# A one-core graph layer: edge groups of 8 tiles in place of 10, 80 one-hot columns in place of 96, dense blocks of 256 nodes in place of 384

## The chip, the cores and the metric

The kernel runs on one core of a Trainium2 chip. The metric is device time in microseconds, from one launch, median of the runs shown. TensorE is called PE, VectorE DVE, ScalarE ACT, GpSimd POOL and SyncE SP, as in the profile.

## The reference, cut to what matters

There are 6250 nodes with 96 features and 106250 edges, sorted by their destination. Each edge has a source node, a destination node and 96 attributes of its own.

```
h    = relu(layernorm(x))                       # 6250 x 96
msg  = relu(h[src] + edge_attr)                 # 106250 x 96
aggr = segment_sum(msg, dst)                    # edges are sorted by dst
y    = relu((h + aggr) @ W1 + b1) @ W2 + b2
out  = x + h + relu(y)
```

## The kernel before, in words

**Nodes.** x is loaded as 16 blocks of 384 nodes and a tail of 106 (`BC`, `BN`, `NJ`). DVE and ACT normalise them into `hm`. SP stores h to an HBM table `h_rows` (L316 to L320), and loads it back as `table`, three bf16 parts of every row (`PARTS`), split by ACT and DVE (L478 to L486, L743 to L754). PE also transposes h, in steps of one block, and ACT copies each step into `sums`, 96 features by 6250 nodes (L490 to L499, L921 to L934).

**Edges.** The edges go in groups of `EG` = 10 tiles of 128 edges: 83 groups, and a tail of 10 edges. A group sits in one of `NS` = 4 sets of buffers. Nine tiles of a group get their source rows by an indirect DMA of 128 rows each, issued by POOL (`gather`, L384); the tenth is fetched by TensorE: DVE compares the node numbers with the group's 128 sources and makes one-hot columns (`choose_rows`, L675, two halves of `choose`, each free again when PE has read it), and PE multiplies 49 of them with `table` (`fetch_rows`, L938), 49 matmuls of 288 columns. The first 8 groups (`FG`) have no such tile: POOL gathers all ten. The first 4 of these gather from x itself and are normalised by DVE (`row_moments`, L656); all later gathers read `h_rows`.

**Order of one group.** DVE makes the one-hot columns `pick` that place each edge on one of `WIN` = 96 nodes from the group's first destination on (L694), makes `choose` for the next group, sums the three parts of PE's fetched rows (L703), waits for the attributes and for the last gather, adds sources to attributes (L726), and adds the previous group's result from PSUM into `sums` (`add_window`, L730). ACT takes the relu (L466). PE's order is the fetch for group g+1 and then the `window` of group g, one matmul a tile (each recorded as two instructions), `msg` against `pick` (L908). SP reloads `idx` of a set when the set's add is done, and `msg` when the set's window is done (`load_idx`, L269, `load_attr`, L281); each group's four transfers stand behind one another on SP's queue. POOL's program is a plain list: for each group, wait for its `idx`, then issue its gathers.

**Dense layers.** One block a round of 4 groups goes through W1 and W2, `LAG` = 5 rounds behind (`layer1`, `layer2`, `finish_block`); the last block and the tail come behind the last window (L1007 to L1013). Before the first of these rounds DVE adds h to all of x in one instruction (L798). The last group's add and relu go in two steps (`last_steps`). If a group's destinations span more than `WIN` nodes, or a block was done too early, a flag is set and a slow second pass runs (`is_outside`, `is_redo`).

**Lines of the rows.** L396 is POOL's gather from x, L386 that from `h_rows`, L272 the load of `idx`, L284 that of attributes, L471 ACT's square root for the first four groups' statistics, L721 the last group's add, L945 the fetch matmul, L917 the window matmul, L964 the W1 matmul.

Of the kernel before, what the change touches and what calls it, by code (L numbers as in the profile page):

```python
# [28 lines left out]
def gnn_kernel(nc, x, src, dst, edge_attr, W1, b1, W2, b2, out):  # L29
# [5 lines left out]
    EG = 10  # L35
# [3 lines left out]
    NG = E // GE  # L39
    TE = E - NG * GE  # L40
    assert 0 < TE <= P and NG <= P and TE <= EG
    WIN = 96
# [4 lines left out]
    assert 1 < PEELED < NS  # L47
# [3 lines left out]
    BC = 3  # L51
# [10 lines left out]
    LAG = 5  # L62
    EARLY = ROUNDS - LAG
    AJ = 2
    assert NM + P == P * (-(-N // P))
    assert 0 < NT <= P and NJ % 2 == 0 and EARLY < NJ
# [6 lines left out]
    last_steps = ((0, EG - 3), (EG - 3, EG))  # L73

    e_groups = edge_attr[0:NG * GE, :].rearrange("(g e) d -> g e d", e=GE)
# [4 lines left out]
    src_groups = src[0:NG * GE].rearrange("(g e) -> g e", e=GE)  # L80
    src_main = src_groups[:, 0:GPE].rearrange("g (p j) -> p g j", j=PG)
    src_last = src_groups[:, GPE:GE].rearrange("g (p o) -> p g o", o=1)
    dst_main = dst[0:NG * GE].rearrange("(g e) -> g e", e=GE)

    with ExitStack() as ctx:
# [174 lines left out]
        LT = 5  # L260
        LB = EG // LT
        hcopy_steps = NJ + 1
# [5 lines left out]
        def _(sp):  # L268
# [41 lines left out]
            sp.dma_start(t_msg[:, :], edge_attr[NG * GE:E, :]).then_inc(t_attr_in, 16)  # L310
# [36 lines left out]
            with sp.If(is_outside == 1):  # L347
                sp.wait_ge(out_ready, NJ + 1)
                with sp.Fori(1, NG + 1) as nth:
# [20 lines left out]
        def _(pool):  # L370
# [30 lines left out]
            pool.wait_ge(edges_in, 48)  # L401
# [12 lines left out]
            for s in range(PEELED):  # L414
                pool.wait_ge(idx_in[s], (ROUNDS + FR + 1) * 16)
                before = last_steps[0][1] if s == PEELED - 1 else PG
                gather(idx[s], hsrc[s], gathered[s], range(before))
                gather(idx[s], hsrc[s], last_gathered, range(before, PG))

            pool.wait_ge(bases_ready, 1)  # L420
            with pool.If(pool.value_load(outside[0:1, 0:1], min_val=0, max_val=1) == 1):
                with pool.Fori(2 * 16, (NG + 1) * 2 * 16, 2 * 16) as arrived:
                    pool.wait_ge(h_stored, 48)
                    pool.wait_ge(f_idx_in, arrived)
                    gather(idx[0], hsrc[0], f_gathered, range(EG))
                pool.wait_ge(f_summed, NG + 1)
# [7 lines left out]
        def _(act):  # L434
            act.dma_start(dst_row[:, :], dst_main).then_inc(edges_in, 16)
            act.dma_start(tail_src[:, :], src[NG * GE:E].rearrange("(e o) -> e o", o=1)).then_inc(edges_in, 16)
            act.dma_start(tail_dst[:, :], dst[NG * GE:E].rearrange("(o e) -> o e", o=1)).then_inc(edges_in, 16)
# [60 lines left out]
            act.wait_ge(h_tr, NJ + 1)  # L498
            nc.scalar.copy(sums[:, NM:N], tr_ps[NJ % 2][0:D, 0:NT]).then_inc(h_copied, 1)  # L499
# [62 lines left out]
        def _(dve):  # L562
# [60 lines left out]
            dve.wait_ge(edges_in, 48)  # L623
# [12 lines left out]

            for k in range(LB):
                dve.wait_ge(list_tr, k + 1)
                nc.vector.tensor_copy(relT[:, :, k * LT:(k + 1) * LT],
                                      tr_ps[k % 2][:, 0:LT * NG].rearrange("p (j g) -> p g j", j=LT)  # L640
                                      ).then_inc(list_copied, 1)
# [48 lines left out]
            def group(g, s, rnd, last=False):  # L690
# [7 lines left out]
                fetches = not isinstance(g, int) or g >= FG  # L698
                if not last and (not isinstance(g, int) or g + 1 >= FG):
                    choose_rows(g + 1, (s + 1) % NS, rnd + (s + 1) // NS)  # L700
# [12 lines left out]
                elif last:  # L713
                    for n, (j0, j1) in enumerate(last_steps):
                        if n:
                            add_window(g - 1, s - 1, rnd)
                            dve.wait_ge(last_gathered, 16 * (PG - j0))
# [99 lines left out]
            with dve.If(is_outside == 1):  # L817
# [13 lines left out]
                for k in range(LB):  # L831
                    dve.wait_ge(far_tr, k + 1)
                    nc.vector.tensor_copy(relT[:, :, k * LT:(k + 1) * LT],
                                          tr_ps[k % 2][:, 0:LT * NG].rearrange("p (j g) -> p g j", j=LT)
# [29 lines left out]
                with dve.Fori(1, NG + 1) as nth:  # L864
# [4 lines left out]
                    with dve.Fori(0, NB) as w:  # L869
                        add_block(nth, w, True)  # L870
                dve.wait_ge(f_attr_in, 32 * NG + 16)
                dve.wait_ge(f_gathered, 16 * EG * NG + 16)
# [18 lines left out]
        def _(pe):  # L891
# [6 lines left out]
            for k in range(LB):  # L898
                for t in range(LT):
                    last = nc.tensor.transpose(tr_ps[k % 2][:, t * NG:(t + 1) * NG], tile_of(rel_row, k * LT + t),  # L900
                                               ident[0:NG, 0:NG])
# [6 lines left out]
            def window(s, rnd, steps=((0, EG),)):  # L908
# [5 lines left out]
                for n, (j0, j1) in enumerate(steps):  # L914
                    pe.wait_ge(relu_done[s], rnd + 1 + n)
                    for j in range(j0, j1):
                        last = nc.tensor.matmul(win_ps[s % 2][0:D, 0:WIN], msg[s][:, j * D:(j + 1) * D],  # L917
                                                pick[s][:, j, :], start=(j == 0), stop=(j == EG - 1))
# [4 lines left out]
            for j in range(NJ):  # L923
                pe.wait_ge(h_done, 1 + j // (NJ // 2))
                if j >= 2:
                    pe.wait_ge(h_copied, j - 1)
                for t in range(BC):
                    last = nc.tensor.transpose(tr_ps[j % 2][0:D, t * P:(t + 1) * P], hm[:, j, t * D:(t + 1) * D],  # L928
                                               ident[:, :])
                last.then_inc(h_tr, 1)  # L930
                if j == NJ // 2:
                    window(0, FIRST)
            pe.wait_ge(h_copied, NJ - 1)
            nc.tensor.transpose(tr_ps[NJ % 2][0:D, 0:NT], ht[0:NT, :], ident[0:NT, 0:NT]).then_inc(h_tr, 1)  # L934
# [15 lines left out]
            def step(g, s, rnd):  # L950
                if not isinstance(g, int) or g + 1 >= FG:
# [50 lines left out]
            window(PEELED - 1, ROUNDS, last_steps)  # L1002
# [12 lines left out]
            with pe.If(is_outside == 1):  # L1015
                pe.wait_ge(far_rows, 1)
                for k in range(LB):
                    for t in range(LT):
                        last = nc.tensor.transpose(tr_ps[k % 2][:, t * NG:(t + 1) * NG], tile_of(far_row, k * LT + t),
                                                   ident[0:NG, 0:NG])  # L1020
# [3 lines left out]
                with pe.Fori(1, NG + 1) as nth:  # L1024
                    pe.wait_ge(far_rows, 1)
                    pe.wait_ge(f_relu, nth)
                    with pe.Fori(0, NB) as w:
# [5 lines left out]
                        last.then_inc(f_multiplied, 1)  # L1033
                pe.wait_ge(f_relu, NG + 1)
# [38 lines left out]
```

## Time and profile before

| | us |
|---|---|
| median of 3 runs (989.88, 992.98, 1068.16) | 992.98 |
| the profiled execution, its own time | 990.78 |
| its span, first to last instruction | 988.9 |
| busy: PE, DVE, POOL, ACT | 710.1, 591.3, 737.8, 129.2 |
| mean granted TensorE clock | 0.925 of full speed |

The page's busy time counts POOL's indirect DMAs for as long as POOL works on one; the gap of about 0.30 us between two of them stands as idle time "issue". The span leaves 1.9 us of the profiled execution outside. A timeline row gives the start and the duration, both in us, and in brackets the idle time of the engine before it.

### The profile page before, as it was taken

Reading aid. Unit: us, or ns where it says so; the run is one execution under the profiler, and the core shown is the slowest. Engines: PE = TensorE matmul, PEld = TensorE weight load, DVE = VectorE, ACT = ScalarE, POOL = GpSimd, SP = SyncE. Lnnn points to the kernel's source line nnn. Section 1 sums busy time; section 2 is a strip of 40 time slices with the busy share of each in tenths; the row PEclk is TensorE's granted clock in tenths of the full one; section 3 lists DMA queues with packets and bytes.
Section 4 is the critical chain, followed back from the end, with each engine's and each line's share of the span. In section 5 each row is a group of like instructions: output and inputs, shape, how many; then the busy total and the mean of one; then the engine's idle time right before and its main releaser. Section 6 shows DMA issues by size and latency. Waiting matters only on the chain.

```text
span 988.9 us, 15351 instructions
## 1 busy us (share of the span) xinstructions
PE 710.1 (72%) x5531; PEld 566.3 (57%) x5531; DVE 591.3 (60%) x835; ACT 129.2 (13%) x147; POOL 737.8 (75%) x766
## 2 busy tenths in 40 slices
PE   0064387767778887878868788878787778878784
PEld 0044366656556665666656666666666666656663
DVE  0968665566666556665566655666556665566652
ACT  3343200010001011110111010110101110101101
POOL 5777877777877777777777777777777777777773
PEclk9995789998989999999999999999999999999997
DMA  4643533333334433434333443334443344334321
GB/s 134 193 133 77 151 88 90 85 84 87 90 71 90 107 91 85 93 84 111 85 91 86 94 109 85 91 85 95 97 96 84 92 89 109 91 83 92 87 67 31
DMA packets 79592, 93.60 MB, mean 95 GB/s; under 512 B 40789, under 2 KB 56533, under 8 KB 79320
## 3 DMA queue, kind: packets, MB, share of 16 engines
q0 software_dynamic: 24192, 37.16, 20.1%
q1 hardware_dynamic: 55278, 55.82, 18.5%
q10 hardware_dynamic: 106, 0.43, 0.1%
q8 instruction: 8, 0.13, 0.1%
q14 instruction: 8, 0.07, 0.0%
HBM read 88.52 MB, written 4.81 MB: 94 GB/s over the span
## 4 chain that ended last, share of the span: by engine, by line
POOL 67%; issue 23%; DVE 3%; DMA 3%; PE 2%; ACT 1%; POOLq 1%; SPq 0%; DVEq 0%
POOL hsrc L386 67%; DMA xm<-x 2%; DVE stats L607 1%; PE win_ps L917 1%; ACT sums L492 0%; PE tr_ps L928 0%; DVE hm L598 0%; DVE hm L596 0%; DMA hsrc<-h_rows,idx 0%; DMA idx<-src 0%; SPq L272 0%; POOLq L409 0%; SPq L274 0%; DVE e_stats L660 0%; PE tr_ps L900 0%
## 5 line engine op out<-in xcount | busy, mean ns | idle before, releaser
L386 POOL DMA_INDIRECT hsrc<-h_rows,idx x715 | 692.9, 969 | 219.6 <-issue 217.3
L945 PE MATMUL row_ps<-table,choose 128*128 128x288 bf16 x3675 | 481.9, 293 | 41.2 <-DVE choose L686 41.1
L945 PEld LDWEIGHTS row_ps<-table,choose 128*128 128x128 bf16 x3675 | 363.4, 100 | 148.9 <-DVE choose L686 44.2
L917 PE MATMUL win_ps<-pick,msg 128*96 128x96 f32 x1660 | 190.7, 281 | 152.4 <-ACT msg L466 146.6
L726 DVE TENSOR_TENSOR msg<-msg,hsrc 128x960 f32<-128x960 f32 x78 | 90.8, 1165 | 327.9 <-DMA hsrc<-h_rows,idx 327.9
L917 PEld LDWEIGHTS win_ps<-pick,msg 128*96 128x96 f32 x1660 | 179.5, 193 | 178.0 <-issue 176.8
L686 DVE TENSOR_TENSOR choose<-col_ids,const_ps 128x3200 bf16<-128x3200 bf16 (+1 forms) x150 | 261.5, 1784 | 4.5 <-DVE const_ps L681 0.2
L466 ACT ACTIVATE msg<-msg 128x960 f32<-128x960 f32 x82 | 82.2, 1003 | 781.6 <-DVE msg L726 772.5
L694 DVE TENSOR_TENSOR pick<-const_ps,relT 128x960 f32<-128x960 f32 x83 | 95.3, 1148 | 0.9 <-issue 0.5
L396 POOL DMA_INDIRECT hsrc<-x,idx x40 | 42.7, 1066 | 18.2 <-issue 11.9
L900 PE MATMUL tr_ps<-ident,rel_row 83*128 83x83 f32 x10 | 1.6, 348 | 50.2 <-DVE span L634 50.2
L964 PE MATMUL tr_ps<-sums,w 96*96 (+1 forms) x32 | 19.8, 704 | 22.8 <-DVE sums L740 22.8
L703 DVE TENSOR_REDUCE hsrc<-row_ps 128x96 f32<-128x288 f32 x75 | 33.8, 451 | 0.0
L900 PEld LDWEIGHTS tr_ps<-ident,rel_row 83*128 83x128 f32 x10 | 1.4, 223 | 50.2 <-issue 50.2
L740 DVE TENSOR_TENSOR sums<-sums,win_ps 96x96 f32 x83 | 20.2, 243 | 5.0 <-PE win_ps L917 4.9
L607 DVE BATCH_NORM_STATS2 stats<-xm 128x6 f32<-128x96 f32 x48 | 7.8, 242 | 24.2 <-DMA xm<-x 24.2
L678 DVE TENSOR_SCALAR src_off<-src_all,row 128x128 bf16<-128x128 int32 x75 | 21.1, 282 | 0.0
L964 PEld LDWEIGHTS tr_ps<-sums,w 96*96 96x96 f32 x32 | 3.9, 161 | 27.6 <-issue 26.9
L681 DVE COPY const_ps<-src_off 128x64 int32<-128x64 int32 x75 | 17.1, 228 | 2.6
L928 PE MATMUL tr_ps<-ident,hm 128*96 128x128 f32 x48 | 9.7, 343 | 7.3 <-ACT sums L492 6.9
L928 PEld LDWEIGHTS tr_ps<-ident,hm 128*96 128x96 f32 x48 | 6.2, 157 | 10.5 <-issue 9.9
L971 PE MATMUL y_ps<-w2b,act 97*128 97x96 f32 x90 | 12.1, 270 | 0.0
(107 smaller groups left out, 142.0 us busy)
## 6 DMA issues: line engine op xcount, KB each, us to landing
msg<-edge_attr SPq DMA_DIRECT2D x83, 432.0 KB
hsrc<-h_rows,idx POOLq DMA_INDIRECT x715, 2.4
src_all<-src SPq DMA_DIRECT2D x75, 64.0 KB, 3.0
msg<-edge_attr SPq DMA_DIRECT2D x83, 48.0 KB
xm<-x SPq DMA_DIRECT2D x2, 1152.0 KB, 23.2
h_rows<-hm SPq DMA_DIRECT2D x2, 1152.0 KB, 4.7
out<-hm SPq DMA_DIRECT2D x16, 144.0 KB
idx<-src SPq DMA_DIRECT2D x83, 4.5 KB
```

Source lines behind the costliest of these rows:

```text
L386: nc.gpsimd.indirect_dma_start(out=hsrc_s[:, j * D:(j + 1) * D], out_offset=None, in_=h_rows, in_offset=bass.IndirectOffsetOnAxis(ap=idx_s ...
L396: nc.gpsimd.indirect_dma_start(out=hsrc[s][:, j * D:(j + 1) * D], out_offset=None, in_=x, in_offset=bass.IndirectOffsetOnAxis(ap=idx[s][:, ...
L466: nc.scalar.activation(msg[s][:, :], msg[s][:, :], ACT.Relu).then_inc(relu_done[s], 1)
L678: nc.vector.tensor_scalar(src_off[:, :], src_all[s][:, :], row0[:, 0:1], None, ALU.subtract).then_inc(src_off_ready, 1)
L686: nc.vector.tensor_tensor(choose[:, k0:k1, :], col_ids[:, k0:k1, :], src_ps.unsqueeze(1).broadcast_to([P, k1 - k0, P]), ALU.is_equal).then ...
L694: nc.vector.tensor_tensor(pick[s][:, :, :], node_ps.unsqueeze(1).broadcast_to([P, EG, WIN]), relT[:, bass.ds(g, 1), :].rearrange("p g j -> ...
L703: nc.vector.tensor_reduce(hsrc[s][:, PG * D:EG * D], row_ps[s % 2][:, 0:PARTS * D].rearrange("p (c d) -> p d c", c=PARTS), AX.X, ALU.add). ...
L726: nc.vector.tensor_tensor(msg[s][:, :], msg[s][:, :], hsrc[s][:, :], ALU.add).then_inc(summed[s], 1)
L740: nc.vector.tensor_tensor(sums[:, bass.ds(first, WIN)], sums[:, bass.ds(first, WIN)], win_ps[s % 2][0:D, 0:WIN], ALU.add).then_inc(added[s ...
L917: last = nc.tensor.matmul(win_ps[s % 2][0:D, 0:WIN], msg[s][:, j * D:(j + 1) * D], pick[s][:, j, :], start=(j == 0), stop=(j == EG - 1))
L945: last = nc.tensor.matmul(row_ps[s % 2][:, 0:PARTS * D], choose[:, k, :], table[:, k, :, :].rearrange("p c d -> p (c d)"), start=(k == 0), ...
L964: nc.tensor.matmul(tr_ps[k][0:D, 0:BN], w1[:, :], blocks[:, bass.ds(j, 1), :, :].rearrange("f j t p -> f (j t) p"), start=True, stop=True) ...
```

## The change

Groups have 8 tiles, seven gathered and one fetched by PE. 106250 edges make 103 such groups; the 778 edges left make a last group of 6 tiles, all gathered (`RT`, `load_part`), and a tail of 10 edges. `pick` and the windows have 80 columns. Blocks have 256 nodes: 24 of them and the same tail of 106 nodes; the dense layers follow `LAG` = 3 rounds behind, in 25 rounds of 4 groups. PE's transposes of h are done two blocks (512 columns) at a step. The loads of the destination list on ACT's queue become six in place of three. The fallback code is changed in the same way and is left out here.

```diff
-    EG = 10
+    EG = 8
-    NG = E // GE
-    TE = E - NG * GE
-    WIN = 96
+    NF = E // GE
+    E0 = NF * GE
+    RT = (E - E0) // P
+    E1 = E0 + RT * P
+    TE = E - E1
+    NG = NF + 1
+    WIN = 80
-    BC = 3
+    BC = 2
-    LAG = 5
+    LAG = 3
-    AJ = 2
+    AJ = 3
-    last_steps = ((0, EG - 3), (EG - 3, EG))
+    last_steps = ((0, RT - 3), (RT - 3, RT))
...
+            def load_part(s, rnd):
+                sp.wait_ge(summed[s], rnd)
+                sp.dma_start(idx[s][:, 0:RT], src_part).then_inc(idx_in[s], 16)
+                sp.wait_ge(multiplied[s], rnd)
+                for j0, j1 in last_steps:
+                    sp.dma_start(msg[s][:, j0 * D:j1 * D], e_part[:, j0 * D:j1 * D]).then_inc(attr_in[s], 16)
...
-            for s in range(PEELED):
+            for s in range(PEELED - 1):
                 load_group(ROUNDS * NS + s, s, ROUNDS)
+            load_part(PEELED - 1, ROUNDS)
...
             for s in range(PEELED):
                 pool.wait_ge(idx_in[s], (ROUNDS + FR + 1) * 16)
-                before = last_steps[0][1] if s == PEELED - 1 else PG
-                gather(idx[s], hsrc[s], gathered[s], range(before))
-                gather(idx[s], hsrc[s], last_gathered, range(before, PG))
+                if s < PEELED - 1:
+                    gather(idx[s], hsrc[s], gathered[s], range(PG))
+            gather(idx[PEELED - 1], hsrc[PEELED - 1], gathered[PEELED - 1], range(*last_steps[0]))
+            gather(idx[PEELED - 1], hsrc[PEELED - 1], last_gathered, range(*last_steps[1]))
...
-            act.dma_start(dst_row[:, :], dst_main).then_inc(edges_in, 16)
+            act.dma_start(dst_row[0:NF, :], dst_main).then_inc(edges_in, 16)
...
+            part_row = dst_row[NF:NG, 0:GPE].rearrange("g (p j) -> g p j", j=PG)
+            act.dma_start(part_row[:, :, 0:RT], dst_part).then_inc(edges_in, 16)
+            act.dma_start(part_row[:, :, RT:PG], dst_part[:, :, 0:PG - RT],
+                          allow_slow_non_contiguous=True).then_inc(edges_in, 16)
+            act.dma_start(dst_row[NF:NG, GPE:GE], dst[E1 - P:E1].rearrange("(o e) -> o e", o=1)).then_inc(edges_in, 16)
...
-            for j in range(NJ):
+            for j in range(NH):
                 act.wait_ge(h_tr, j + 1)
-                nc.scalar.copy(sums[:, j * BN:(j + 1) * BN].rearrange("f (p t) -> f t p", t=BC),
-                               tr_ps[j % 2][0:D, 0:BN].rearrange("f (t p) -> f t p", t=BC)).then_inc(h_copied, 1)
-                if j == NJ // 2:
+                nc.scalar.copy(
+                    sums[:, j * HB * BN:(j + 1) * HB * BN].rearrange("f (b p t) -> f b t p", p=P, t=BC),
+                    tr_ps[j % 2][0:D, 0:HB * BN].rearrange("f (b t p) -> f b t p", b=HB, t=BC)).then_inc(h_copied, 1)
+                if j == NH // 2:
                     relu(0, FIRST)
-                if j == NJ // 2 + 3:
+                if j == NH // 2 + 2:
                     std_of_rows(1)
...
-            window(PEELED - 1, ROUNDS, last_steps)
+            window(PEELED - 1, ROUNDS, RT, last_steps)
```

`HB` is 2 and `NH` is 12. `PEELED`, the groups behind the rounds, is 3 before and 4 after.

## Rows read from the trace of the kernel before

**Rows 1.** The page's chain that ended last, shares of the span by engine.

```profile
POOL 67%; issue 23%; DVE 3%; DMA 3%; PE 2%; ACT 1%; POOLq 1%; SPq 0%; DVEq 0%
```

**Rows 2.** Groups by line and shape: count, busy us, mean ns, idle before.

```profile
L386 POOL DMA_INDIRECT hsrc<-h_rows,idx x715 | 692.9, 969 | 219.6 <-issue 217.3 <-DMA idx<-src 2.3
...
L686 DVE TENSOR_TENSOR choose<-col_ids,const_ps 128x3200 bf16<-128x3200 bf16 x75 | 136.6, 1821 | 4.4 <-DVE const_ps L681 0.2
...
L726 DVE TENSOR_TENSOR msg<-msg,hsrc 128x960 f32<-128x960 f32 x78 | 90.8, 1165 | 327.9 <-DMA hsrc<-h_rows,idx 327.9
...
L721 DVE TENSOR_TENSOR msg<-msg,hsrc 128x288 f32<-128x288 f32 x1 | 0.5, 459 | 1.3 <-DMA hsrc<-h_rows,idx 1.3
```

**Rows 3.** Timeline of one group in the rounds, 505 to 518 us.

```profile
505.84 0.95 POOL L386 DMA_INDIRECT hsrc<-h_rows,idx  x1 [0.30 <-issue]
505.85 1.18 DVE L726 TENSOR_TENSOR msg<-msg,hsrc 128x960 f32<-128x960 f32 x1 [3.85 <-DMA hsrc<-h_rows,idx]
...
508.21 1.91 PE L917 MATMUL win_ps<-pick,msg 128*96 128x96 f32 x20 [2.01 <-ACT msg L466]
...
510.28 0.33 SPq L284 DMA_DIRECT2D msg<-edge_attr  x1
...
510.62 6.18 PE L945 MATMUL row_ps<-table,choose 128*128 128x288 bf16 x49 [0.51 <-DVE choose L686]
...
517.17 1.16 DVE L726 TENSOR_TENSOR msg<-msg,hsrc 128x960 f32<-128x960 f32 x1 [4.57 <-DMA hsrc<-h_rows,idx]
```

**Rows 4.** Windows of 11.25 us, 118.50 to 962.25: one of them, and the sum.

```profile
512.25:523.50 11.25, 8.54 (x64) 6.97 (x62) 6.61 (x9) 1.00 (x1) 8.51 (x10) 0.85 0.34 85
...
sum 843.75, PE 664.50 PEld 528.76 DVE 513.12 ACT 83.89 POOL 639.58; mean PE 8.86 PEld 7.05 DVE 6.84 ACT 1.12 POOL 8.53
```

**Rows 5.** Timeline of the start, 45 to 79 us.

```profile
45.00 0.81 DVE L625 CAST dstf<-dst_row 83x1280 f32<-83x1280 int32 x1
...
51.77 0.34 SPq L322 DMA_DIRECT2D choose<-h_rows  x1
...
62.10 0.94 POOL L396 DMA_INDIRECT hsrc<-x,idx  x1 [0.30 <-issue]
62.14 0.33 SPq L272 DMA_DIRECT2D idx<-src  x1
...
64.85 0.97 POOL L386 DMA_INDIRECT hsrc<-h_rows,idx  x1 [0.62 <-DMA idx<-src]
...
71.84 0.29 ACT L471 ACTIVATE e_rstd<-e_var,eps 128x10 f32<-128x10 f32 x1
...
76.07 0.33 SPq L272 DMA_DIRECT2D idx<-src  x1
...
78.78 0.94 POOL L386 DMA_INDIRECT hsrc<-h_rows,idx  x1 [1.73 <-DMA idx<-src]
```

**Rows 6.** Timeline, 92 to 283 us: POOL beside DVE's long and short adds.

```profile
92.17 3.57 POOL L386 DMA_INDIRECT hsrc<-h_rows,idx  x1 [0.30 <-issue]
...
265.73 6.02 POOL L386 DMA_INDIRECT hsrc<-h_rows,idx  x1 [0.31 <-issue]
...
265.81 4.95 DVE L798 TENSOR_TENSOR xm<-xm,hm 128x4608 f32<-128x4608 f32 x1
...
281.24 1.16 DVE L726 TENSOR_TENSOR msg<-msg,hsrc 128x960 f32<-128x960 f32 x1 [4.40 <-DMA hsrc<-h_rows,idx]
...
282.04 1.18 POOL L386 DMA_INDIRECT hsrc<-h_rows,idx  x1 [0.30 <-issue]
```

**Rows 7.** Timeline of the end, 975 to 987 us.

```profile
975.79 0.94 POOL L386 DMA_INDIRECT hsrc<-h_rows,idx  x1 [0.30 <-issue]
...
978.28 0.46 DVE L721 TENSOR_TENSOR msg<-msg,hsrc 128x288 f32<-128x288 f32 x1 [1.30 <-DMA hsrc<-h_rows,idx]
...
981.61 1.24 PE L964 MATMUL tr_ps<-sums,w 96*96 96x384 f32 x2 [0.44 <-DVE sums L740]
...
986.09 0.32 SPq L299 DMA_DIRECT2D out<-out_t  x1
```

More of the change, by code:

```diff
@@ L258, in gnn_kernel @@
         out_stored = sem("out_stored")
-        LT = 5
-        LB = EG // LT
-        hcopy_steps = NJ + 1
+        lists = ((0, EG // 2), (EG // 2, EG))
+        LB = len(lists)
+        assert (EG - EG // 2) * NG <= 512
+        HB = 2
+        NH = NJ // HB
+        hcopy_steps = NH + 1
         block = ctx.enter_context(nc.Block())
@@ L425, in _ @@
                     gather(idx[0], hsrc[0], f_gathered, range(EG))
+                pool.wait_ge(f_idx_in, NG * 2 * 16)
+                gather(idx[0], hsrc[0], f_gathered, range(RT))
                 pool.wait_ge(f_summed, NG + 1)
@@ L634, in _ @@
             nc.vector.tensor_tensor(span[:, :], top[:, :], base[:, :], ALU.subtract).then_inc(rows_ready, 1)
-            for k in range(LB):
+            for k, (j0, j1) in enumerate(lists):
                 dve.wait_ge(list_tr, k + 1)
-                nc.vector.tensor_copy(relT[:, :, k * LT:(k + 1) * LT],
-                                      tr_ps[k % 2][:, 0:LT * NG].rearrange("p (j g) -> p g j", j=LT)
+                nc.vector.tensor_copy(relT[:, :, j0:j1],
+                                      tr_ps[k % 2][:, 0:(j1 - j0) * NG].rearrange("p (j g) -> p g j", j=j1 - j0)
                                       ).then_inc(list_copied, 1)
@@ L697, in group @@
                     ALU.is_equal).then_inc(picked[s], 1)
-                fetches = not isinstance(g, int) or g >= FG
-                if not last and (not isinstance(g, int) or g + 1 >= FG):
+                fetches = not last and (not isinstance(g, int) or g >= FG)
+                if not last and (not isinstance(g, int) or FG <= g + 1 < NF):
                     choose_rows(g + 1, (s + 1) % NS, rnd + (s + 1) // NS)
@@ L830, in _ @@
                 nc.vector.memset(eps[:, :], EPS).then_inc(f_added, 1)
-                for k in range(LB):
+                for k, (j0, j1) in enumerate(lists):
                     dve.wait_ge(far_tr, k + 1)
-                    nc.vector.tensor_copy(relT[:, :, k * LT:(k + 1) * LT],
-                                          tr_ps[k % 2][:, 0:LT * NG].rearrange("p (j g) -> p g j", j=LT)
+                    nc.vector.tensor_copy(relT[:, :, j0:j1],
+                                          tr_ps[k % 2][:, 0:(j1 - j0) * NG].rearrange("p (j g) -> p g j", j=j1 - j0)
                                           ).then_inc(far_copied, 1)
@@ L896, in tile_of @@
                 return v[:, GPE:GE] if j == PG else v[:, 0:GPE].rearrange("g (p j) -> g j p", j=PG)[:, j, :]
-            for k in range(LB):
-                for t in range(LT):
-                    last = nc.tensor.transpose(tr_ps[k % 2][:, t * NG:(t + 1) * NG], tile_of(rel_row, k * LT + t),
+            for k, (j0, j1) in enumerate(lists):
+                for j in range(j0, j1):
+                    last = nc.tensor.transpose(tr_ps[k % 2][:, (j - j0) * NG:(j - j0 + 1) * NG], tile_of(rel_row, j),
                                                ident[0:NG, 0:NG])
@@ L906, in _, with window @@
                                 ).then_inc(bases_tr, 1)
-            def window(s, rnd, steps=((0, EG),)):
+            def window(s, rnd, tiles=EG, steps=((0, EG),)):
                 pe.wait_ge(picked[s], rnd + 1)
@@ L1016, in _ @@
                 pe.wait_ge(far_rows, 1)
[L1017 to L1020, printed above, removed]
+                for k, (j0, j1) in enumerate(lists):
+                    for j in range(j0, j1):
+                        last = nc.tensor.transpose(tr_ps[k % 2][:, (j - j0) * NG:(j - j0 + 1) * NG],
+                                                   tile_of(far_row, j), ident[0:NG, 0:NG])
                     last.then_inc(far_tr, 1)
@@ L1033, in _ @@
                         last.then_inc(f_multiplied, 1)
+                pe.wait_ge(f_relu, NG)
+                with pe.Fori(0, NB) as w:
+                    pe.wait_ge(f_picked, NF * NB + w + 1)
+                    pe.wait_ge(f_added, NF * NB + w + 1)
+                    for j in range(RT):
+                        last = nc.tensor.matmul(win_ps[0][0:D, 0:WIN], msg[0][:, j * D:(j + 1) * D],
+                                                pick[0][:, j, :], start=(j == 0), stop=(j == RT - 1))
+                    last.then_inc(f_multiplied, 1)
                 pe.wait_ge(f_relu, NG + 1)
```

79 lines of the change are left out of this document (48 added, 31 removed).

## The prediction

> **What bounds the kernel.** Read the chain of waits first: two thirds of the span are POOL's and 23% are "issue" [rows 1]. The groups by line say what both are: 715 indirect gathers with 692.9 us of work and 217.3 us of the gap of 0.30 us that stands ahead of each [rows 2]. So the chain is one list of gathers, back to back. Its pitch comes from the timeline: from the gather at 282.04 [rows 6] to the one at 505.84 [rows 3] POOL issues 179 of them, 223.8 us, 1.25 us each. The pitch crosses group and loop borders without a step. From 78.78 [rows 5] to the last at 975.79 [rows 7] there are 705 gathers; 704 pitches of 1.25 are 880.0 us, and 897.0 passed: 17.0 us of stalls, nearly all in the start and in one place at 265.73.
>
> Next, who waits for whom in a group. DVE stood idle 3.85 and 4.57 us before its add, each time for the gather's landing [rows 3], and 327.9 us in all [rows 2]. PE's fetch of 49 matmuls takes 6.18 us and its window 1.91 us in a group of 9 x 1.25 = 11.25 us. The sum over 75 such windows gives PE 8.86 and DVE 6.84 us of 11.25 [rows 4]. Neither holds POOL: a set's `idx` comes three groups ahead.
>
> **The gathers.** Before: 40 from x, one for the tail and 80 - 40 + 75 x 9 = 715 from h. After: 32 from x, one for the tail, 4 x 8 + 95 x 7 + 6 = 703 from h (groups 8 to 102 have one fetched tile each, the last has none). 20 fewer in all, but 8 of these are x gathers. Are they worth 8 x 1.25? They end at 62.10 before, so at about 53.0 after, when h is stored already (51.77) [rows 5]; but the next gather needs `idx[0]` anew, and that load waits for DVE's add of group 0: it is issued at 62.14, and POOL goes on at 64.85, 2.7 us behind it. So the x gathers become free, and the start hangs on DVE.
>
> **The start.** DVE runs from 45.00 to 62.14 over lists of 1280 entries and rows of 960 columns, which become 1024 and 768. A fifth of 17.1 us is 3.4, the most it can give; the least is 0. An add of 960 takes 1165 ns, of 288 459 ns [rows 2], so 1.05 ns a column and some 0.16 us that stays: I take 2.3. Group 4's gathers start at 62.5. Group 5 is next: its `idx` load at 76.07 stands behind ACT's square root at 71.84 [rows 5]. In ACT's order the root follows copies of 12 x 384 = 4608 columns before and 9 x 512 = 4608 after, so the copies cost the same. What moves: ACT starts them about 1.7 us earlier (DVE's shorter lists), the window between them has 16 instructions instead of 20 (some 0.7 us), DVE's four wide operations behind the root lose 0.2 us each. So 3.0 us: group 5 starts at 75.8 instead of 78.78. The bounds: 78.8 (nothing moves) and 62.5 + 8 x 1.25 = 72.5 (it does not wait at all). The three added DMA issues on ACT's queue end long before DVE's 45.00; I cost them at nothing, and 1 us if DVE waited for them.
>
> **The list.** From group 5 on: 24 + 665 + 6 = 695 gathers, 694 pitches, 867.5 us. The stalls stay at 17.0: the long DVE operations that make them (the table's parts, the add of h to all of x) keep their sizes; at most 2 of it goes with the narrower ones. The last gather starts at 75.8 + 867.5 + 17.0 = 960.3, against 975.79.
>
> **What hides the rest.** A group's period falls from 11.25 to 7 x 1.25 = 8.75 us, but what DVE and PE do for the fetched tile does not shrink. DVE: two halves of `choose`, 1.82 us the larger [rows 2], the add 0.96, `pick`, sum and small ones: 6.84 less about 0.2 for the add, 0.3 for `pick` and 0.1 for the blocks is 6.2 to 6.6, so at least 2.1 us idle. PE: 6.18 and a window of 1.27 (16 of 20 instructions and 80 of 96 columns) to 1.53 (instructions alone), and 0.3 for the dense blocks: 7.8 to 8.0 at full clock. 95 groups of fetch instead of 75 cost nothing as long as that stays under 8.75; without this cover, each 0.1 us over is 9.5 us. SP issues the same four transfers each 8.75 us; the attributes of a group go out 4.4 us after an add before (510.28) and about 3.6 after it now, in time four groups ahead. Their transfer may touch the landing of the next group's last gather; between 0 and 5 us in all, I take 0. Narrower windows, blocks and relus are off the chain.
>
> **The end.** From the last gather to the end of the span takes 13.1 us. The last group's second half has three tiles as before, but the first half's three are long done, so PE has 6 instructions left behind the last relu instead of a queue of 20: about 1.0 us less before the W1 matmul (981.61). Two blocks of 256 follow instead of one of 384: a W1 matmul of 2/3 of 1.24 us more, smaller steps behind it: 0.5 more. 12.6 us, between 12 and 14.
>
> **Sum.** 960.3 + 12.6 = 972.9 us of span, 974.8 with the 1.9 outside it, against 990.78 of the profiled execution: 16.0 less, 1.6%. The undisturbed runs lie 0.9 below and 2.2 above that execution; I add 0.7: 975.5. A measurement of this kernel tells about 2% from no change, so this is within it.
>
> **The port: a row and a rule.** DVE's add of h to x, 4.95 us long, held a gather for 6.02 us; the row at 92.17 shows 3.57. But the add of each group, 1.16 us, mostly stops nothing: at 505.85 it began 0.01 us behind a gather that took 0.95. At 281.24 another add ran into the gather of 282.04, which took 1.18: 0.23 lost [rows 3, 6]. So what counts is where in the pitch the add begins. It begins when the group's last gather lands, 2.49 us after its start (975.79 to 978.28, the last group's, [rows 7]), that is two pitches on, just behind a gather's start. I take 0 for the 95 adds, now 0.2 us shorter, and keep 0.7 each as the upper end.
> The Trainium skill, page "SBUF — State Buffer", section "SBUF: two separate sides", says that the pair of ports that VectorE and GpSimd share is an exclusive lock: an operation of VectorE with two SBUF inputs holds it whole, and the other blocks. By that alone every add could cost POOL its 0.96 us, 95 x 0.96 = 91 us, and the time would be about 1066; the gather at 282.04 agrees that it can happen, the one at 505.84 that it need not.
>
> **Rivals.**
> *The start gives more.* POOL does not wait for group 5 (3.3 us earlier than I take), and the narrower operations stall it 1 to 2 us less: 970 to 971. For it: nothing but ACT's order holds group 5. Against: that order is unchanged.
> *PE becomes the bound.* Full clock leaves 0.75 us a group. A stretch in the rounds was granted 0.85 of full speed [rows 4], a mix of PE's two levels, 2.4 and 1.2 GHz. At a steady 0.85, 7.8 / 0.85 = 9.2 us a group, 0.45 over POOL's, 43 us: 1018, slower. It decides from a mean clock of about 0.89 in the rounds. Against: PE stood idle for 2.0 and 0.5 us ahead of its two tasks [rows 3] when the clock was lost now and then, and has less of that now. For a dip in the clock only now and then, 980 to 990.
> *The add slides into the gather (the slower side).* If the denser transfers land the last gather 0.6 us or more later, the add begins more than 0.43 into the pitch (the loss at 282.04 less the 0.2 by which the add shrinks) and costs up to 0.7 each: at 0.4 each 38 us, 1013; at 0.7, 1042; if every add held a gather for its whole 0.96, 1066. It decides from that landing on. Against: 1.16 us of add fits today, and DVE has 2 us to spare.
> *The change takes the slow pass.* 1024 sorted edges cover 60.2 nodes on average; counted on the reference's inputs, the widest group spans 66 of 80, and no block is done early. Not taken.
>
> **Chances.** My forecast 0.62, with its own range 971 to 980; the start gives more 0.15; a PE that is bound now and then 0.12 (a steady one 0.03 of these); the sliding add 0.06; small delays of several kinds, 980 to 988, 0.05. Faster by over 2% means under 973.1: 0.13 of the start's 0.15 and 0.09 of the forecast's low end, 0.22. Slower by over 2%, above 1012.8: 0.03 and 0.03, 0.06. The rest, 0.72, is within 2%. The range leaves a tenth at each end: 968 to 987.
>
> **What would show it.** Right: 703 gathers from h at 1.25 us, seven of them from add to add (8.75 us); group 5's first gather near 75.8; the last near 960; DVE idle 2 us before each add, for the gather; the granted clock near 1.00 in the rounds, as PE's idle time falls to about 0.8 us a group. Wrong: gathers of 1.2 us and more beside DVE's adds in the rounds; POOL waiting for `idx`; DVE's waiting moved from the gather to PE's fetch or window; a gather pitch that is not 1.25; `idx[1]` loaded no earlier than 76.

## The result and the profile after

The change made the kernel 0.7% faster: 984.41 us, median of 5 runs (983.28 to 984.64), against 991.38 for the kernel before, measured again beside it. The ratio is 0.9928 [0.9909, 0.9948]; it leaves out one slow run of the kernel before (1068.16 us). The forecast was 975.5 and a gain of 1.6%. The sign was right and the time lies within the outer range, 968 to 987, but not within the forecast's own, 971 to 980: 9 us of the expected gain are missing. The profiled execution took 984.62 us, with a span of 982.8 against the 972.9 of the prediction's sum.

The chain by engine, from the page of the kernel after, answers to [rows 1]:

```profile
POOL 68%; issue 25%; DVE 3%; DMA 3%; PE 1%; POOLq 1%; SPq 0%; ACT 0%; DVEq 0%
```

It is still one list of gathers. The groups by line of the kernel after (count, busy us, mean ns, idle before) answer to [rows 2]:

```profile
L410 POOL DMA_INDIRECT hsrc<-h_rows,idx x703 | 694.1, 987 | 223.4 <-issue 214.1
...
L762 DVE TENSOR_TENSOR msg<-msg,hsrc 128x768 f32<-128x768 f32 x99 | 95.4, 963 | 185.2 <-DMA hsrc<-h_rows,idx 184.9
```

There are 12 gathers fewer from h, and yet POOL's work on them is 1.2 us more than before: one takes 987 ns on average instead of 969. 703 gathers at 18 ns more are 12.7 us. So the page alone shows that the gain went into longer gathers, before any timeline is read.

The start and the end of the list, from the timeline of the kernel after, answer to [rows 5] and [rows 7]:

```profile
62.03 0.97 POOL L410 DMA_INDIRECT hsrc<-h_rows,idx  x1 [9.34 <-DMA idx<-src]
...
69.59 0.33 SPq L283 DMA_DIRECT2D idx<-src  x1
...
969.32 0.95 POOL L410 DMA_INDIRECT hsrc<-h_rows,idx  x1 [0.30 <-issue]
...
972.84 1.25 PE L960 MATMUL win_ps<-pick,msg 128*96 128x80 f32 x6 [2.42 <-ACT msg L570]
...
974.51 2.02 PE L1008 MATMUL tr_ps<-sums,w 96*96 96x256 f32 x4 [0.42 <-DVE sums L776]
```

Group 4 starts at 62.03 and waits 9.34 us for its `idx`: the eight x gathers saved give nothing, as forecast. Eight gathers on, group 5 starts at 73.19 without a wait. From there to 969.32 are 694 pitches, 867.5 us, and 896.1 passed: 28.6 us of stalls, against 17.0 before and in the forecast. From the last gather to the end of the span it takes 13.5 us; PE has six instructions left behind the last relu, as forecast, and W1 is four instructions, 2.02 us together, in place of two, 1.24.

A group in the rounds, from the timeline of the kernel after, answers to [rows 3]. It is the stretch in which a stall arises:

```profile
589.81 7.85 PE L989 MATMUL row_ps<-table,choose 128*128 128x288 bf16 x49 [2.59 <-DVE choose L722]
...
592.30 0.99 DVE L762 TENSOR_TENSOR msg<-msg,hsrc 128x768 f32<-128x768 f32 x1 [0.52 <-DMA hsrc<-h_rows,idx]
...
597.49 1.51 PE L960 MATMUL win_ps<-pick,msg 128*96 128x80 f32 x16
...
598.55 0.95 POOL L410 DMA_INDIRECT hsrc<-h_rows,idx  x1 [0.30 <-issue]
...
599.17 0.33 SPq L295 DMA_DIRECT2D msg<-edge_attr  x1
...
602.12 0.96 DVE L762 TENSOR_TENSOR msg<-msg,hsrc 128x768 f32<-128x768 f32 x1 [2.30 <-DMA hsrc<-h_rows,idx]
602.30 1.60 POOL L410 DMA_INDIRECT hsrc<-h_rows,idx  x1 [0.30 <-issue]
...
606.51 0.33 SPq L295 DMA_DIRECT2D msg<-edge_attr  x1
...
607.95 0.94 POOL L410 DMA_INDIRECT hsrc<-h_rows,idx  x1 [0.30 <-issue]
...
610.46 0.95 POOL L410 DMA_INDIRECT hsrc<-h_rows,idx  x1 [0.31 <-issue]
...
610.60 0.96 DVE L762 TENSOR_TENSOR msg<-msg,hsrc 128x768 f32<-128x768 f32 x1 [2.24 <-DMA hsrc<-h_rows,idx]
```

Read it from below. The gather at 607.95 is the last of its group, and DVE's add follows 2.65 us behind its start, at 610.60, just behind the start of another gather (610.46): POOL loses nothing. The last gather of the group before started at 598.55, and its add came 3.57 us behind, at 602.12. That is 0.18 us ahead of the gather of 602.30, which then took 1.60 us instead of 0.95. What differs is the load of attributes: issued at 606.51 in the good group, 4.09 behind the add of 602.12 and before the last gather starts; at 599.17 in the bad one, 6.87 us behind the add of 592.30 and 0.62 behind the start of the last gather, whose landing it crosses. It is late because its window is late (597.49), behind a fetch that took 7.85 us, which itself had waited 2.59 us for DVE.

What DVE had waited for is seen in the groups that lead to the next such stall, at 638.05 (timeline of the kernel after, from 612 us on), and in the list of DVE's waits (engine and line, who is waited for, us in total, times, longest):

```profile
612.40 0.62 PE L1008 MATMUL tr_ps<-sums,w 96*96 x2
...
614.88 6.18 PE L989 MATMUL row_ps<-table,choose 128*128 128x288 bf16 x49 [0.52 <-DVE choose L722]
...
619.32 0.96 DVE L762 TENSOR_TENSOR msg<-msg,hsrc 128x768 f32<-128x768 f32 x1 [2.47 <-DMA hsrc<-h_rows,idx]
...
620.89 0.58 PE L1015 MATMUL y_ps<-w2b,act 97*128 97x96 f32 x4
...
621.65 0.36 DVE L812 SCALAR_TENSOR_TENSOR hm<-y_ps,xm 128x192 f32 x1 [1.20 <-PE y_ps L1015]
...
625.43 7.66 PE L989 MATMUL row_ps<-table,choose 128*128 128x288 bf16 x49 [2.58 <-DVE choose L722]
...
638.05 1.65 POOL L410 DMA_INDIRECT hsrc<-h_rows,idx  x1 [0.30 <-issue]
```

```profile
DVE msg L762 <- DMA hsrc<-h_rows,idx: 184.9, 94, 6.4
DVE hm L812 <- PE y_ps L1015: 29.9, 22, 3.0
```

The W1 matmul of this round's block is done at 613.0 (L1008), but W2 (L1015) stands in PE's order behind the fetch (614.88, 6.18 us long) and begins only at 620.89. DVE's finish of the block (L812) comes right behind the add of 619.32 and waits 1.20 us for it, with `pick` and the whole `choose` of the next group queued behind. So PE idles 2.58 us, and its next fetch is granted the lower level of the clock for a part of its time and takes 7.66 us. In the kernel before, the same finish waited 0.9 us in all, in 3 places: there the fetch from 510.62 ended at 516.80, ahead of the add at 517.17 [rows 3].

Windows of one group's 8.75 us in the kernel after (busy us and instructions of PE, PEld, DVE, ACT and POOL, then granted clock, DMA share and GB/s), two of 91 from 160 us on, and the sum, answer to [rows 4]:

```profile
606.25:615.00 8.75, 8.19 (x70) 6.63 (x69) 6.44 (x10) 1.31 (x2) 6.62 (x8) 1.00 0.37 94
...
623.75:632.50 8.75, 7.07 (x46) 5.13 (x47) 7.95 (x9) 0.84 (x1) 6.62 (x8) 0.80 0.42 103
...
sum 796.25, PE 721.40 PEld 585.08 DVE 569.40 ACT 85.40 POOL 605.02; mean PE 7.93 PEld 6.43 DVE 6.26 ACT 0.94 POOL 6.65
```

One group in four, the one behind the finish, runs at a lower mean clock, in most rounds 0.80, a mix of 1.2 and 2.4 GHz. Over the timelines, the attributes go out 4.03 us behind an add in the median, but 6.1 to 8.0 in 22 of 87 groups; before, it was 4.57 in the median and 5.9 at most. From 160 us on there are 20 stalls of 0.14 to 0.80 us, 11.2 in all, and three more between 120 and 153; each is one gather beside a group's add. Of the 20, 14 with 7.9 us lie in the group behind a finish, 16 to 17 us after it begins. The other six, 3.3 us, lie in other groups.

### The profile page after: what moved, and what is told of

Its sections match the earlier page's. It is cut to its first block, busy times and chain, and to the rows that moved or that the text cites. A ratio compares the mean times of both kernels' runs of the same rounds, so it can differ in the third digit from the quotient of the medians.

```text
span 982.8 us, 18159 instructions
## 1 busy us (share of the span) xinstructions
PE 802.7 (82%) x6525; PEld 651.8 (66%) x6525; DVE 678.5 (69%) x998; ACT 132.7 (14%) x172; POOL 730.6 (74%) x746
## 4 chain that ended last, share of the span: by engine, by line
POOL 68%; issue 25%; DVE 3%; DMA 3%; PE 1%; POOLq 1%; SPq 0%; ACT 0%; DVEq 0%
POOL hsrc L410 68%; DMA xm<-x 2%; DVE stats L643 1%; DVE hm L634 0%; DVE hm L632 0%; DMA hsrc<-h_rows,idx 0%; POOLq L433 0%; DMA idx<-src 0%; SPq L283 0%; PE tr_ps L1008 0%; SPq L285 0%; PE tr_ps L943 0%; POOLq L93 0%; DVE e_stats L696 0%; PE win_ps L960 0%
## 5 line engine op out<-in xcount | busy, mean ns | idle before, releaser
L989 PE MATMUL row_ps<-table,choose 128*128 128x288 bf16 x4655 | 620.2, 296 | 83.8 <-DVE choose L722 83.5
L989 PEld LDWEIGHTS row_ps<-table,choose 128*128 128x128 bf16 x4655 | 465.1, 101 | 221.8 <-DVE choose L722 83.6
L722 DVE TENSOR_TENSOR choose<-col_ids,const_ps 128x3200 bf16<-128x3200 bf16 (+1 forms) x190 | 333.2, 1785 | 28.9 <-PE row_ps L989 23.1
L762 DVE TENSOR_TENSOR msg<-msg,hsrc 128x768 f32<-128x768 f32 x99 | 95.4, 963 | 185.2 <-DMA hsrc<-h_rows,idx 184.9
L960 PE MATMUL win_ps<-pick,msg 128*96 128x80 f32 x1660 | 165.8, 255 | 37.6 <-ACT msg L499 35.0
L499 ACT ACTIVATE msg<-msg 128x768 f32<-128x768 f32 x103 | 86.8, 843 | 769.4 <-DVE msg L762 761.7
L960 PEld LDWEIGHTS win_ps<-pick,msg 128*96 128x96 f32 x1660 | 160.4, 172 | 45.2 <-issue 38.1
L730 DVE TENSOR_TENSOR pick<-const_ps,relT 128x640 f32<-128x640 f32 x104 | 85.6, 823 | 3.3 <-DVE xt L835 0.3
L812 DVE SCALAR_TENSOR_TENSOR hm<-y_ps,xm 128x192 f32 (+1 forms) x23 | 8.2, 357 | 30.0 <-PE y_ps L1015 29.9
L776 DVE TENSOR_TENSOR sums<-sums,win_ps 96x80 f32 x104 | 24.2, 233 | 5.3 <-PE win_ps L960 4.9
L1008 PE MATMUL tr_ps<-sums,w 96*96 (+1 forms) x48 | 15.6, 412 | 0.4 <-DVE sums L776 0.4
L547 ACT ACTIVATE act<-tr_ps,b1c 96x256 f32<-96x256 f32 (+1 forms) x25 | 11.6, 465 | 21.9 <-PE tr_ps L1008 20.3
L1015 PE MATMUL y_ps<-w2b,act 97*128 97x96 f32 x92 | 13.9, 274 | 0.0
L1015 PEld LDWEIGHTS y_ps<-w2b,act 97*128 97x128 f32 x92 | 12.8, 197 | 1.0 <-ACT act L547 0.5
```

Source lines behind the costliest of these rows:

```text
L499: nc.scalar.activation(msg[s][:, :], msg[s][:, :], ACT.Relu).then_inc(relu_done[s], 1)
L722: nc.vector.tensor_tensor(choose[:, k0:k1, :], col_ids[:, k0:k1, :], src_ps.unsqueeze(1).broadcast_to([P, k1 - k0, P]), ALU.is_equal).then ...
L730: nc.vector.tensor_tensor(pick[s][:, :, :], node_ps.unsqueeze(1).broadcast_to([P, EG, WIN]), relT[:, bass.ds(g, 1), :].rearrange("p g j -> ...
L762: nc.vector.tensor_tensor(msg[s][:, :], msg[s][:, :], hsrc[s][:, :], ALU.add).then_inc(summed[s], 1)
L776: nc.vector.tensor_tensor(sums[:, bass.ds(first, WIN)], sums[:, bass.ds(first, WIN)], win_ps[s % 2][0:D, 0:WIN], ALU.add).then_inc(added[s ...
L989: last = nc.tensor.matmul(row_ps[s % 2][:, 0:PARTS * D], choose[:, k, :], table[:, k, :, :].rearrange("p c d -> p (c d)"), start=(k == 0), ...
```

## The experiments

Theory A: the finish of a dense block waits for W2 behind the fetch; that makes the attributes late, their load pushes the landing of the last gather, and the add slides into POOL's next gather. The rivals: the denser transfers alone do it, wherever they lie, or the store of the block (B); DVE itself comes late to the add behind a finish, whatever the transfers do (C); the width of the windows matters (D). Each ratio is to the kernel before, on the same chip.

**1. W2 ahead of the fetch.** One call is moved in PE's loop; nothing else.

```diff
                 for s in range(NS):
+                    if s == FB + 1:
+                        layer2(0, i - (LAG - 1))
                     fetch_rows(i * NS + s + 1, (s + 1) % NS)
...
-                    if s == FB + 1:
-                        layer2(0, i - (LAG - 1))
                     window(s, i)
```

> The changed kernel with one edit: in each round the W2 matmuls of the dense block stand ahead of TensorE's fetch for the next group, not behind it. Theory A (the finish of a dense block waits on DVE for W2, which stands behind a 6.2 us fetch; so choose, fetch, window and the attributes' load come late, the load crosses the landing of the last gather, and the add then holds the next gather): the wait of about 1.4 us ahead of the finish is gone, the stalls in the rounds fall from some 12 us to under 4, the last gather of the list starts near 961 instead of 969, the time is 973 to 977. Theory B (the denser transfers alone, or the store of the block, delay the landing): the finish no longer waits, but one add a round still comes about 1 us late and costs POOL 0.6 us; the time stays at 982 to 985.

975.9 us, ratio 0.9841 [0.9807, 0.9875]. The finish and its neighbours, from the timeline of this kernel:

```profile
579.11 0.36 DVE L812 SCALAR_TENSOR_TENSOR hm<-y_ps,xm 128x192 f32 x1
...
582.88 6.18 PE L989 MATMUL row_ps<-table,choose 128*128 128x288 bf16 x49 [1.39 <-DVE choose L722]
...
590.58 0.33 SPq L295 DMA_DIRECT2D msg<-edge_attr  x1
...
595.36 0.96 DVE L762 TENSOR_TENSOR msg<-msg,hsrc 128x768 f32<-128x768 f32 x1 [2.47 <-DMA hsrc<-h_rows,idx]
```

The finish no longer waits, the fetch takes 6.18 us again, and the attributes go out 4.07 us behind the add (586.51). The stalls behind 160 us fall from 11.2 us in 20 places to 3.2 in 7, and the granted clock of that stretch rises from 0.95 to 0.99. What is left, 3.2 us, is about what the kernel after had in its other groups, 3.3; its cause is open. The order of two calls was worth 8.5 us; the ratios, 0.9928 and 0.9841, have intervals that do not meet. That the time is close to the 975.5 forecast for the change itself is partly luck: group 5 starts 2.1 us earlier here than forecast (73.69), the stalls are 1.2 longer and the end 0.9.

**2. Attributes of one tile in place of seven.** The wait for W2 stays, and the transfers keep their places; six sevenths of the bytes of the larger one go.

```diff
-                sp.dma_start(msg[s][:, 0:PG * D], e_main[:, bass.ds(g, 1), :]).then_inc(attr_in[s], 16)
+                width = PG * D if rnd is FIRST else D
+                sp.dma_start(msg[s][:, 0:width], e_main[:, bass.ds(g, 1), 0:width]).then_inc(attr_in[s], 16)
```

> The changed kernel, but from the second round of sets on only one of seven gathered tiles' attributes is loaded, and the fetched tile's (the other six tiles of a group keep old numbers, so that part of the input is left out). Theory A and B: with 48 + 48 KB a group in place of 336 + 48 no load is left to cross the gathers, so every add begins within 0.3 us of the same place in the pitch, although the finish still waits about 1.3 us; stalls in the rounds under 4 us, time 973 to 977. Theory C (DVE itself is late behind the finish and begins the add late, whatever the transfers do): one add a round still begins about 1 us late, stalls stay near 12 us, time 982 to 985.

972.8 us, ratio 0.9799 [0.9759, 0.9839]. The finish still waits, 33.1 us in 23 places. The timeline of this kernel, in a group whose load comes late:

```profile
597.88 1.51 PE L961 MATMUL win_ps<-pick,msg 128*96 128x80 f32 x16
...
599.09 0.94 POOL L411 DMA_INDIRECT hsrc<-h_rows,idx  x1 [0.30 <-issue]
...
599.55 0.33 SPq L296 DMA_DIRECT2D msg<-edge_attr  x1
...
601.82 0.96 DVE L763 TENSOR_TENSOR msg<-msg,hsrc 128x768 f32<-128x768 f32 x1 [1.62 <-DMA hsrc<-h_rows,idx]
```

The window is late, and the load goes out 0.46 us behind the start of the last gather, as in the kernel after (0.62). But it is small, and the add comes 2.73 us behind that start instead of 3.57. In 20 of 87 groups the load is more than 6 us behind an add (22 in the kernel after), the fetch behind the finish still loses clock in most rounds, and the store of the block is where it was. Yet only three stalls are left behind 160 us, 1.3 us in all. So the bytes that cross the landing are the link between PE's delay and POOL; C falls, and so does the store. And with run 1, where the bytes are all there and the stalls are mostly gone, the rest of B falls: the density does little harm where the load keeps clear of the landing.

**3. 96 one-hot columns.** `WIN = 96` in place of 80.

> The changed kernel with 96 one-hot columns in place of 80. By the prediction's costs the narrower windows are off the chain: PE's window is up to 0.3 us longer and DVE's pick 0.17 us, inside the slack; the time is 983 to 986. Theory D (PE is so near to POOL's period that each 0.3 us of a group counts): up to 95 x 0.3 = 28 us more, 995 to 1012. By theory A, once a round the attributes' load is another 0.3 us later, so the stall a round grows by at most 0.3 us, 23 rounds: 984 to 991.

982.31 us, ratio 0.9899 [0.9868, 0.993]. `pick` takes 951 ns instead of 823 and a window's matmul 256 instead of 255; there are 25 stalls of 11.1 us in all behind 160 us, as in the kernel after, and the finish waits 34.5 us. The time lies just under the 983 to 986 of the prediction's costs, and the stalls did not grow, as theory A had allowed for. Its stalls ahead of 160 us were some 3 us less and its group 5 came 1.6 us later (74.80), which no theory here is about. The interval meets that of the kernel after, so the narrower columns bring nothing that can be seen: D is out, and what the prediction costed at nothing was nothing.

**4. Six gathers a group.** The seventh tile's gather is left out from group 8 on, and DVE's waits count one less. It asks where the next bound lies.

```diff
-                    gather(idx[s], hsrc[s], gathered[s], range(PG))
+                    gather(idx[s], hsrc[s], gathered[s], range(PG - 1))
```

> The changed kernel with one gather less in each of the 95 groups that have a fetched tile (that tile's sources are not read, so that part of the sum is wrong). POOL's period falls from 8.75 to 7.50 us. If a group's chain through PE and DVE is shorter than that, the time falls by 95 x 1.25 = 119 us to 866. By the prediction's sum for PE (7.8 to 8.0 us a group at full clock) PE takes over as the bound: 95 x (8.75 - 7.9) = 81 us less, about 904, POOL waits for its idx loads, and TensorE's granted clock in the rounds is 0.98 or more. If DVE and PE wait for each other, more than 8.2 us a group, 930 or more.

959.4 us, ratio 0.9664 [0.9624, 0.9705]: 95 gathers less, 119 us of POOL's list, brought 25. This is the third expectation: POOL waits for `idx` (97.2 us in all, 9.4 of them at the start), but the clock is 0.94 in the rounds, not 0.98, because DVE and PE wait for each other. DVE's waits of this kernel, and its adds over one round, from the timeline:

```profile
DVE hm L812 <- PE y_ps L1015: 114.1, 23, 5.1
```

```profile
598.18 0.96 DVE L762 TENSOR_TENSOR msg<-msg,hsrc 128x768 f32<-128x768 f32 x1
...
605.53 0.96 DVE L762 TENSOR_TENSOR msg<-msg,hsrc 128x768 f32<-128x768 f32 x1
...
611.74 0.36 DVE L812 SCALAR_TENSOR_TENSOR hm<-y_ps,xm 128x192 f32 x1 [5.07 <-PE y_ps L1015]
...
615.52 7.85 PE L989 MATMUL row_ps<-table,choose 128*128 128x288 bf16 x49 [2.61 <-DVE choose L722]
...
617.73 0.96 DVE L762 TENSOR_TENSOR msg<-msg,hsrc 128x768 f32<-128x768 f32 x1 [0.23 <-DVE hsrc L739]
...
625.56 0.96 DVE L762 TENSOR_TENSOR msg<-msg,hsrc 128x768 f32<-128x768 f32 x1
```

From add to add it is 7.35 us where PE alone sets the pace, 12.20 in the group with the finish, and 7.83 in the next, behind the slowed fetch (7.5 to 9.1 over the rounds). A round takes 34.4 to 36.0 us, 35.0 in the mean, and 4 x 8.75 = 35.0 is POOL's list with seven gathers. So, by this estimate, PE and the finish left the kernel after about no slack in a round, where the prediction has 0.75 us a group; 4.85 us of a round are what the wait for W2 adds.

**5. DVE's long instructions in pieces**, on top of run 1. `rest_of_h` and `low_part` go in pieces of 480 elements, the add of h to x in eight of 576.

```diff
-            nc.vector.tensor_tensor(xm[:, :, :], xm[:, :, :], hm[:, :, :], ALU.add).then_inc(xh_done, 1)
+            for j in range(0, NJ, 3):
+                part = nc.vector.tensor_tensor(xm[:, j:j + 3, :], xm[:, j:j + 3, :], hm[:, j:j + 3, :], ALU.add)
+            part.then_inc(xh_done, 1)
...
+                for c0 in range(0, k1 - k0, 5):
+                    c1 = min(c0 + 5, k1 - k0)
+                    part = nc.vector.tensor_tensor(h[:, c0:c1, :], h[:, c0:c1, :], table[:, k0 + c0:k0 + c1, 0, :],
+                                                   ALU.subtract)
+                part.then_inc(wave_rest, 1)
```

> The kernel with W2 first (e1), and DVE's five long operations with two SBUF inputs cut into pieces of at most 576 columns (0.5 to 0.8 us each): the four that split h into its parts (2.6 us each) and the add of h to all of x (4.9 us). Theory A (the port is taken an instruction at a time, and POOL gets in between two pieces): the gathers beside them lose 0.7 us at most each, the five stalls of 2.5, 2.5, 2.1, 1.7 and 3.8 us fall to some 6 together, and the time by 5 to 8 us to 968 to 971. Theory E (DVE's pieces follow one another without a gap, so POOL waits for the last): the stalls stay or grow by the pieces' fixed 0.16 us, the time stays at 975 to 978.

968.21 us, ratio 0.9763 [0.9729, 0.9797], faster than both kernels and, by the intervals, than run 1. POOL beside the add of h to x, first in one instruction in the kernel after, then in pieces (timelines; each answers to the row at 265.73 in [rows 6]):

```profile
153.77 4.96 DVE L834 TENSOR_TENSOR xm<-xm,hm 128x4608 f32<-128x4608 f32 x1
154.81 4.74 POOL L410 DMA_INDIRECT hsrc<-h_rows,idx  x1 [0.30 <-issue]
```

```profile
150.67 5.48 DVE L842 TENSOR_TENSOR xm<-xm,hm 128x576 f32<-128x576 f32 x8
...
151.93 1.02 POOL L410 DMA_INDIRECT hsrc<-h_rows,idx  x1 [0.31 <-issue]
153.26 1.03 POOL L410 DMA_INDIRECT hsrc<-h_rows,idx  x1 [0.30 <-issue]
...
155.94 1.03 POOL L410 DMA_INDIRECT hsrc<-h_rows,idx  x1 [0.30 <-issue]
```

In one instruction the add takes 4.96 us and costs POOL 3.79. In eight it takes 5.48 and costs four gathers 0.08 each. The table's four parts cost 8.5 us in the kernel after and 4.9 here; one gather still took 3.67 us beside five pieces (86.11), so pieces do not always help, and why that one was held is open. A part of the gain went back: `idx` of group 5 came later here, and POOL waited 2.26 us for it.

The Trainium skill, page "SBUF — State Buffer", section "SBUF: two separate sides", says that the pair of ports is held for the whole of one instruction. The long add agrees: its gather ended behind it. Gathers that came in between the eight pieces agree too; the gather of 86.11 does not show a release between pieces.

**6. Groups of 7 tiles** (`EG = 7`, `WIN = 64`, `LAG = 6`), on top of run 1: six gathers a group instead of seven, and 118 groups.

> The kernel with W2 first (e1) with groups of 7 tiles (6 gathered, 1 fetched; 118 of them and a last group of 4), 64 columns, the dense blocks 6 rounds behind. Six gathers gave a period of 7.35 us for PE where nothing waited for the finish (e5), so POOL's 6 x 1.25 = 7.5 should still be the bound if theory A holds: 685 gathers from group 5 on instead of 695, 12.5 us less, and a tail with one block less; 960 to 965. If W2 and its finish still put some 2 us on a round, PE is the bound in part: 30 rounds, 2 us each, 970 to 985.

972.07 us, ratio 0.9808 [0.9774, 0.9842]: no gain over run 1 that the intervals show, though POOL has 11 gathers fewer from h. The time lies in the range of the second expectation, but not for its reason: the finish does not wait for W2. An add from the timeline of this kernel:

```profile
595.45 0.33 SPq L295 DMA_DIRECT2D msg<-edge_attr  x1
595.54 0.94 POOL L410 DMA_INDIRECT hsrc<-h_rows,idx  x1 [0.30 <-issue]
...
598.86 0.86 DVE L762 TENSOR_TENSOR msg<-msg,hsrc 128x672 f32<-128x672 f32 x1 [1.77 <-DMA hsrc<-h_rows,idx]
599.28 1.25 POOL L410 DMA_INDIRECT hsrc<-h_rows,idx  x1 [0.30 <-issue]
```

With 7.5 us a group there is no place left for the load: it goes out 3.4 us ahead of the next add, beside the last gather that this add waits for (595.54), and the add comes 3.32 us behind that gather's start. The next gather (599.28) takes 1.25 us. There are 73 stalls behind 160 us, 28.8 us in all; 3.9 of that is one gather beside the add of h to x, the rest are gathers beside groups' adds. DVE's idle time ahead of the adds stays on the landing. PE is busy 96% of that stretch at a granted clock of 1.00, so PE was near its limit; but POOL waited for `idx` only at the start. This is the mechanism of the prediction's rival of the sliding add, in some 70 of 100 groups.

## Why the prediction was right in kind and wrong in size

| step | forecast | measured |
|---|---|---|
| group 4's first gather | 62.5 | 62.03 |
| group 5's first gather | 75.8, between 72.5 and 78.8 | 73.19 |
| stalls from there on | 17.0 | 28.6 |
| last gather to the end | 12.6, between 12 and 14 | 13.5 |
| span | 972.9 | 982.8 |

The differences, -2.6, +11.6 and +0.9, are the 9.9 us of the span.

**Right.** The bound and the count of gathers; the pitch of 1.25 us; the free x gathers; the 2.2 to 2.5 us that DVE idles ahead of three adds in four; 7.93 us of PE a group (forecast 7.8 to 8.0) and 6.26 of DVE (6.2 to 6.6); the columns of the window at nothing. The start was between the two ends: POOL did not wait for group 5 in the profiled execution, but it did in runs 3, 4 and 5, at 74.80, 75.31 and 75.40.

**Wrong.** The step that failed is the stalls, in the sentence on the attributes: "Their transfer may touch the landing of the next group's last gather; between 0 and 5 us in all, I take 0." The stalls grew by 11.6 us. Run 1 shows 8 of these to hang on the place of W2, a cause that the text did not name; some 3 stay, with a cause that is open. In the prediction's sum, DVE's 2.1 us of idle time and PE's 7.8 to 8.0 us of 8.75 are sums over a group, and the dense block was put in as 0.3 us of PE. Where its steps fall in a group was not worked out. The rows had it. The fetch began 4.77 us behind an add and took 6.18 [rows 3], so it ends 10.95 behind that add: ahead of the next add in a group of 11.25 us, 2.2 behind it in a group of 8.75. W2 stands behind the fetch, and DVE's finish stands right behind the add. The wait costs DVE some 1.3 us once a round; what it moves, window by window, is the load of attributes, and that costs POOL.

The rival of the sliding add named the right mechanism, but with every add in mind (1013 or more) and a landing "0.6 us or more later" put down to denser transfers. It happened in one group of four, up to 0.8 us each, and through the place of one transfer. The sign given for being wrong, gathers of 1.2 us and more beside DVE's adds, was the right one. The rival of PE as the bound also had a grain: run 4 shows about no slack between a round of PE's order and POOL's list. Its 980 to 990 for a clock lost now and then holds the time, but its path is not the one: with the clock lost as often (0.96 granted in the rounds, 0.95 in the kernel after), run 2 has next to no stalls, and POOL waited for no `idx` in the rounds.

The start was mis-sized the other way: group 5's `idx` was loaded at 69.59 instead of 76.07, 6.5 us earlier where the sum has 3.0. The rows of ACT's copies and of the window between them, first of the kernel before, then of the kernel after (two groups, two rows of a timeline):

```profile
L492 ACT COPY sums<-tr_ps 96x384 f32<-96x384 f32 x16 | 10.2, 674 | 5.5 <-PE tr_ps L928 5.5
66.10 3.35 PE L917 MATMUL win_ps<-pick,msg 128*96 128x96 f32 x20 [1.68 <-ACT msg L466]
```

```profile
L525 ACT COPY sums<-tr_ps 96x512 f32<-96x512 f32 x12 | 7.1, 615 | 4.5 <-PE tr_ps L972 4.4
62.94 1.56 PE L960 MATMUL win_ps<-pick,msg 128*96 128x80 f32 x16 [1.52 <-ACT msg L499]
```

"The copies cost the same" was counted in columns, but a copy of 512 columns took no longer than one of 384, so ACT's work on nine was some 2.5 us less than on twelve; and the window was 1.8 us shorter, not 0.7. That the earlier start made up for part of the stalls is luck. At the end, W1 came 5.2 us behind the last gather (5.8 before, some 4.8 forecast), and what follows it took 8.3 us instead of 7.8: the 0.9 us of the table.

"The granted clock near 1.00 in the rounds" was wrong, it was 0.95: PE idles longer behind the finish, not shorter, and one group in four lost clock. No run sets the clock and the wait apart, but the rounds do in part. In three rounds of the kernel after the fetch behind the finish kept 6.18 us: the attributes went out 5.4 to 5.5 us behind the add, and one of the three groups stalled POOL. In the other 18 the fetch was slowed, the attributes came 6.5 to 8.0 behind the add, and 13 stalled; one of these had waited only 0.07 us for W2. In run 3, nine such fetches kept 6.18 us, and eight of these groups stalled POOL, by 0.17 to 0.56 us. So either can make the load late enough; run 1 takes both away in most rounds.

## What to carry to other kernels

When a period shrinks, don't only add up each engine's work against the new period: lay each wait at its time in the period, and see which pairs change their order (here W2 behind the fetch, and the finish behind the add). Where a transfer's issue hangs on such a pair, ask what lands at that time. In the changed kernel, the order of two calls was worth more than the change itself: 8.5 us against 7.0.

## What the runs showed of the hardware

- Where a load of 336 KB went out 0.6 us behind an indirect gather of 128 rows, the add that waits for that gather came 3.57 us behind the gather's start instead of 2.65 (kernel after); with a seventh of the bytes, 2.73 (run 2).
- An add of 0.96 us that began 0.14 us behind the start of a gather cost POOL nothing; one that began 0.18 ahead of it cost 0.65 (kernel after). A gather that started well inside such an add ended 0.81 to 0.84 us behind the add's end, in the rounds of the kernel after and of runs 3 and 6; so the nearer the add's start is to the gather's, the more it costs. The long add of the kernel before held even a gather that had started 0.08 us ahead of it (265.73 in [rows 6]); why the short adds held none of that kind is open.
- A 4608-column add in eight instructions took DVE 0.52 us more and freed POOL between them: 0.3 us lost instead of 3.79 (run 5). One gather beside five pieces of 480 columns was still held, 3.67 us.
- A copy by ACT from `tr_ps` took 615 ns for 512 columns and 674 ns for 384 (kernels after and before).
